# First cross attention: first pass a round further ahead, the copy of turned maxima shared by two engines, variance exponentials spaced out

## The edit

`LEAD` goes from 11 to 12, so three of the first rounds, not two, hold two rounds of the first pass. The second of two now stands after the values. The turn of the next group's maxima moves from behind the scores of a group's seventh round to the front of that round. Of the two copies per group, ScalarE keeps one and VectorE makes the other (group 0: both on ScalarE); the wait for them moves behind the mask products. The 8 exponentials on `cvar` come after every sixth item instead of every second (two items make a round), and GpSimd's order is adapted.

```diff
@@ -61,7 +61,7 @@
 ITEMS = GROUPS * CHUNKS
 UNITS = ITEMS // 2
 GUNITS = CHUNKS // 2
-START, LEAD = 9, 11
+START, LEAD = 9, 12
 P1_BANKS, P2_BANKS, PV_BANKS = (0, 1, 6), (2, 3, 4), (5, 7)
 CVAR_BANKS = (4, 5)
 
@@ -405,6 +405,15 @@
             engine.tensor_tensor(qblks[:, b], qTs[:, b * S:(b + 1) * S].unsqueeze(1).broadcast_to([P, 4, S]),
                                  hb8.unsqueeze(2).broadcast_to([P, 4, S]), ALU.mult).then_inc(st(f"qblks_{b}"), 1)
 
+        def neg_max(engine, n, halves_in, copied):
+
+            g, b = n // 2, n % 2
+            engine.wait_ge(st("nm_psum"), n + 1)
+            for j in halves_in:
+                r = slice(64 * j + MAX_ROWS, 64 * j + MAX_ROWS + 3)
+                copied(Q6[r, 2 * g:2 * g + 2, b, :],
+                       PS[r, nm_bank(n), 0:128].bitcast(BF16).rearrange("p (h q) -> p h q", h=2)).then_inc(st("nm_rows"), 1)
+
         def k6_sem(hp):
 
             return f"k6_{hp}" if hp < 2 else f"k6_{hp // 2 * 2}"
@@ -543,16 +552,25 @@
                 pool.wait_ge(st("nm_split"), 4 * n + 4)
 
             split_maxima(0)
-            for n in range(8):
-                if n == 4:
-                    split_maxima(1)
+            def context_scaled(n):
                 s = slice(n * 512, (n + 1) * 512)
                 pool.wait_ge(st("crs"), n + 1)
                 pool.tensor_tensor(ctxT[:, s], ctxT[:, s], cvar[:, n, :], ALU.mult).then_inc(st("cscale"), 1)
                 pool.wait_ge(st("cscale"), n + 1)
                 pool.tensor_scalar(ctxT[:, s], ctxT[:, s], W0("lnxw"), W0("lnxb"), ALU.mult, ALU.add)\
                     .then_inc(st("cn_ready"), 1)
-            for n in range(2, GROUPS):
+
+            context_scaled(0)
+            split_maxima(1)
+            context_scaled(1)
+            context_scaled(2)
+            split_maxima(2)
+            for n in (3, 4, 5):
+                context_scaled(n)
+            split_maxima(3)
+            context_scaled(6)
+            context_scaled(7)
+            for n in range(4, GROUPS):
                 split_maxima(n)
             ln(1)
 
@@ -673,25 +691,17 @@
                 log_var(n)
             act.wait_ge(st("cln"), 8)
 
-            def neg_max(n):
-                g, b = n // 2, n % 2
-                act.wait_ge(st("nm_psum"), n + 1)
-                for j in range(2):
-                    r = slice(64 * j + MAX_ROWS, 64 * j + MAX_ROWS + 3)
-                    act.activation(Q6[r, 2 * g:2 * g + 2, b, :],
-                                   PS[r, nm_bank(n), 0:128].bitcast(BF16).rearrange("p (h q) -> p h q", h=2), ACT.Copy)\
-                        .then_inc(st("nm_rows"), 1)
-            neg_max(0)
+            neg_max(act, 0, (0, 1), lambda o, i: act.activation(o, i, ACT.Copy))
             for i in range(ITEMS):
                 act.wait_ge(st("s2_ready"), i + 1)
                 if i >= 3:
                     act.wait_ge(st("pv_done"), i - 2)
                 act.activation(PT0[:, i % 3, :], PS[:, P2_BANKS[i % 3], :], ACT.Exp).then_inc(st("exp0"), 1)
-                if i % 2 and i // 2 < 8:
-
-                    act.activation(cvar[:, i // 2, :], cvar[:, i // 2, :], ACT.Exp, scale=-0.5).then_inc(st("crs"), 1)
+                if i % 6 == 5 and i // 6 < 8:
+
+                    act.activation(cvar[:, i // 6, :], cvar[:, i // 6, :], ACT.Exp, scale=-0.5).then_inc(st("crs"), 1)
                 if i % CHUNKS == CHUNKS - 3 and i // CHUNKS + 1 < GROUPS:
-                    neg_max(i // CHUNKS + 1)
+                    neg_max(act, i // CHUNKS + 1, (0,), lambda o, i: act.activation(o, i, ACT.Copy))
 
             act.wait_ge(st("oT_psum"), B)
             act.activation(oT.rearrange("p b n -> p (b n)"), PS[:, P1_BANKS[2], 0:B * P], ACT.Copy).then_inc(st("oT_ready"), 1)
@@ -1013,7 +1023,7 @@
                                    start=True, stop=True, tile_position=(64 * j, 0))
                 mm.then_inc(st("s1_ready"), 1)
 
-            def neg_max(n):
+            def turn_maxima(n):
                 pe.wait_ge(st("nm_split"), 4 * n + 4)
                 if n == 0:
                     reached(pe, "pv_clear")
@@ -1031,8 +1041,6 @@
                 g, b = n // 2, n % 2
                 if t == 1:
                     keep_busy(P2_BANKS[2], 4)
-                if cc == 0:
-                    pe.wait_ge(st("nm_rows"), 2 * n + 2)
                 if t >= 1:
                     pe.wait_ge(st("exp0"), 2 * t - 1)
                 banks = [PS[:, P2_BANKS[(2 * t + j) % 3], :] for j in range(2)]
@@ -1043,6 +1051,8 @@
                         pe.matmul(banks[j][s].rearrange("p (c h q) -> p c h q", c=2, h=2), identb[r, r],
                                   source[r, 2 * cc:2 * cc + 2, :].unsqueeze(2).broadcast_to([64, 2, 2, S]), start=True,
                                   stop=False, skip_group_check=True, tile_position=(64 * j, 64 * o))
+                if cc == 0:
+                    pe.wait_ge(st("nm_rows"), 2 * n + 2)
                 for q in range(2):
                     c = 2 * cc + q
                     for pp in range(2):
@@ -1082,7 +1092,7 @@
                     context_var(w - 1)
                 if w == 8:
                     context_var(7)
-            neg_max(0)
+            turn_maxima(0)
             reached(pe, "c16")
             reached(pe, "mt_ready")
             pe.wait_ge(L["ms"], 32)
@@ -1106,14 +1116,16 @@
             reached(pe, "o_zero")
             for t in range(UNITS):
                 n, cc = t // GUNITS, t % GUNITS
+                if cc == GUNITS - 2 and n + 1 < GROUPS:
+                    turn_maxima(n + 1)
                 if t + 1 < UNITS:
                     scores_T(t + 1)
-                for w in first_pass(t):
+                for w in first_pass(t)[:1]:
                     scores(w)
-                if cc == GUNITS - 2 and n + 1 < GROUPS:
-                    neg_max(n + 1)
                 values(2 * t)
                 values(2 * t + 1)
+                for w in first_pass(t)[1:]:
+                    scores(w)
 
                 if t == UNITS - 5:
                     pe.wait_ge(st("s1_used"), ITEMS)
@@ -1706,10 +1718,17 @@
             v.wait_ge(st("cvar"), 8)
             v.wait_ge(st("cln"), 8)
             v.memset(PS[:, PV_BANKS[0], :], 0.0).then_inc(mark("o_zero"), 1)
+            def maxima_rows(n):
+
+                neg_max(v, n, (1,), lambda o, i: v.tensor_copy(o, i))
+
             for w in range(START, UNITS):
                 first_maxima(w)
+                if w >= LEAD + GUNITS - 3 and (w - LEAD + 3) % GUNITS == 0:
+                    maxima_rows((w - LEAD + 3) // GUNITS)
                 if w >= GUNITS + LEAD + 3 and (w - LEAD - 3) % GUNITS == 0:
                     sums_out((w - LEAD - 3) // GUNITS - 1)
+            maxima_rows(GROUPS - 1)
             for n in range((UNITS - 1 - LEAD - 3) // GUNITS, GROUPS - 1):
                 sums_out(n)
 
```

## What the kernel has to compute

```python
q = (query @ Wq.T + bq).reshape(Bt, St, H, D).transpose(0, 2, 1, 3)
k = (key @ Wk.T + bk).reshape(Bt, -1, H, D).transpose(0, 2, 1, 3)
v = (value @ Wv.T + bv).reshape(Bt, -1, H, D).transpose(0, 2, 1, 3)
scores = jnp.einsum('bhqd,bhkd->bhqk', q, k) / math.sqrt(D)
scores = jnp.where(mask, scores, neg_inf)
attention = jax.nn.softmax(scores, axis=-1)
out = jnp.einsum('bhqk,bhkd->bhqd', attention, v)
...
# second cross attention: its context is layer-normalised first
(x - mu) * jax.lax.rsqrt(var + LN_EPS) * w + b
```

## Baseline

| | before |
|---|---|
| median of 3 runs | 538.33 us (537.64 to 539.53) |
| profiled execution: its time, its span | 540.31 us, 538.5 us |
| busy over the span | PE 90%, DVE 62%, ACT 57%, POOL 22% |
| TensorE clock granted over the span | 0.987 |
| 90 to 100 us (in the loop): busy of 10 us | PE 8.85, DVE 8.08, ACT 7.81, POOL 0.80 |
| copies of turned maxima (L681) | 16, 50.1 to 144.8 us |

### Profiler output for the unedited kernel

How to read it: one execution, slowest core, us unless ns; L and a number is a source line. 1 busy time by engine, 2 the same in 40 slices (tenths; PEclk the granted TensorE clock), 3 DMA queues, 4 the chain that set the end, 5 groups by cost and what they waited for, 6 DMA issues and landing times. The chain is left out here.

```text
span 538.5 us, 11670 instructions
## 1 busy us (share of the span) xinstructions
PE 482.6 (90%) x4631; PEld 291.7 (54%) x4641; DVE 335.9 (62%) x879; ACT 308.3 (57%) x603; POOL 116.2 (22%) x120
## 2 busy tenths in 40 slices
PE   5899888999899899989997799999978999778897
PEld 2642344444464566955553365765535557435796
DVE  3857888888504787857668765457666554483412
ACT  3766788777754554925756544538845455063452
POOL 3311750000001410134556000027730000111000
PEclk9999899999999899989999999999999999999999
DMA  8446444600000000000000000000000000530000
GB/s 325 114 110 125 101 97 106 235 3 2 2 2 1 1 2 1 3 0 1 1 0 1 0 2 1 2 1 0 2 0 1 1 2 1 233 138 1 1 1 11
DMA packets 4370, 21.99 MB, mean 41 GB/s; under 512 B 1086, under 2 KB 1606, under 8 KB 3286
## 3 DMA queue, kind: packets, MB, share of 16 engines
q1 hardware_dynamic: 4156, 20.72, 12.8%
q0 software_dynamic: 160, 0.52, 0.5%
HBM read 14.29 MB, written 0.13 MB: 27 GB/s over the span
## 5 line engine op out<-in xcount | busy, mean ns | idle before, releaser
L1686 DVE CUSTOM_DVE_ANT_0 mask<-PS,maskq 128x512 bf16<-128x512 f32 x128 | 83.1, 688 | 21.3 <-PE PS L1011 17.7
L689 ACT ACTIVATE mask<-PS 128x512 f32<-128x512 f32 x128 | 74.6, 597 | 21.4 <-PE PS L1051 16.0
L580 POOL TENSOR_TENSOR tiny<-tiny,halves 128x8 f32<-128x8 f32 x34 | 55.6, 1638 | 92.8 <-DVE tiny L1852 92.7
L1979 DVE CUSTOM_DVE_ANT_0 R<-PS,mask 128x512 f32<-128x512 f32 (+1 forms) x60 | 33.8, 608 | 29.0 <-PE PS L1357 28.8
L1357 PE MATMUL PS<-R 64*128 64x512 f32 (+1 forms) x160 | 39.0, 571 | 4.4 <-DVE tiny L1979 4.2
L1067 PE MATMUL PS<-mask,R 128*9 128x128 f32 x1024 | 41.9, 280 | 0.0
L832 ACT ACTIVATE R<-R,tiny 128x2176 f32<-128x2176 f32 x12 | 25.2, 2104 | 24.9 <-DVE tiny L1986 24.9
L1384 PE MATMUL PS<-R 128*64 128x128 f32 x544 | 38.5, 280 | 0.1
L1384 PEld LDWEIGHTS PS<-R 128*64 128x64 f32 x544 | 28.9, 136 | 17.3 <-ACT R L828 7.9
L770 ACT ACTIVATE R<-PS 128x512 f32<-128x512 f32 x34 | 20.3, 597 | 25.5 <-PE PS L1274 23.8
L1043 PE MATMUL PS<-R,c 64*64 64x512 bf16 x256 | 26.8, 407 | 8.9 <-ACT mask L689 8.0
(11 more groups left out here) (328 smaller groups left out, 922.1 us busy)
## 6 DMA issues: line engine op xcount, KB each, us to landing
R<-R SPq DMA_DIRECT2D x96, 64.0 KB
R<-in_w_dram SPq DMA_DIRECT2D x1, 4608.0 KB, 15.0
w<-in_w_dram SPq DMA_DIRECT2D x1, 2989.5 KB, 12.4
w_ctx<-in_ctxT_dram SPq DMA_DIRECT2D x4, 512.0 KB, 5.8
rows<-in_rows_dram SPq DMA_DIRECT2D x1, 996.0 KB, 12.3
c<-in_c_dram SPq DMA_DIRECT2D x1, 647.5 KB, 8.4
w<-in_c_dram SPq DMA_DIRECT2D x1, 576.0 KB, 8.8
R<-R POOLq DMA_DIRECT2D x2, 256.0 KB, 5.8
```

The source lines that it names most:

```text
L580: pool.tensor_tensor(rnk1[:, n % 2, :], ssk1[:, n % 2, :], halves[:, 0:8], ALU.pow).then_inc(st("krn"), 1)
L689: act.activation(PT0[:, i % 3, :], PS[:, P2_BANKS[i % 3], :], ACT.Exp).then_inc(st("exp0"), 1)
L1686: v.tensor_tensor_reduce(junk[:, i % 2, :], PS[:, P1_BANKS[i % 3], :], maskq[:, c * 512:(c + 1) * 512], 1.0, LOWEST, ALU.add, ALU.max, mx0 ...
L1979: v.tensor_tensor_reduce(SC[m % 6][:, k * 512:k * 512 + n], PS[:, 2 * (u % 2) + j, 0:n], mask1[:, pair // PAIRS1, k * 512:k * 512 + n], 1. ...
```

## Expected

The prediction took a ring of waits between ScalarE and TensorE, not either engine's total work, to bound the first cross attention's loop. Sum: 538.3 - 7.4 + 0.8 = 531.7 us, range 529.3 to 534.8.

## On the chip

Run time went down by 1.1%.

The changed kernel takes 532.87 us (median of 19 runs, 530.65 to 538.36) against 538.49 us before in the same comparison; the ratio is 0.9888, 95% interval 0.9864 to 0.9911, so about 6.0 us less, between 4.8 and 7.3; the medians differ by 5.6.

A forecast was written before the change was run, and what follows sets the result against it.

The forecast's parts named there:

- the bubble at the group boundaries: First cross attention's loop, seven group boundaries: rounds of 2.80 instead of 1.44 us; about 1.06 us saved at each, 7.4 us.
- ring of waits: First cross attention's loop: ScalarE and TensorE wait on each other, 1.44 us a round, ScalarE 1.24 busy and 0.20 waiting.
- The split of the maxima comes in time: At group boundaries: GpSimd's split ends at about 90.99 instead of 92.43, 0.5 us before the round that turns the maxima first.
- the risk named for a slower kernel: Late split holds TensorE ahead of the mask product; bubbles stay, doubled round and exponentials add: about 541 us, slower 0.04.
- What is left of a bubble: At each boundary 0.3 us stays: 0.2 from ScalarE's half copy, 0.1 from turns ahead of the mask product.
- The copy shared by two engines: At boundaries: ScalarE copies one half, 0.39 us against 0.20 us of slack, instead of 0.78; VectorE's half falls in its slack.
- The extra doubled round: Loop's start: one more doubled round, partly given back by values going before the second score; charged 0.5 us net.
- the variance exponentials: Eight of 0.62 us leave the doubled rounds where they were partly hidden; charged 0.3 us net, up to 0.16 us each.
- What follows the loop only moves.: Behind the first cross attention's loop: the rest only shifts in time, with no term in the sum.

The follow-up runs named there:

- five variants: Changed kernel, one edit each: both copies on ScalarE 536.0, first pass 11 ahead 537.19, turn behind scores 535.65, variance exponentials every second item 532.49, values behind scores 533.5 us.
- second trace of the kernel before: The kernel before, unedited, run once more for another trace of its loop: 539.73 us, span 537.9 us.

## Review

### Why the prediction was right, and which of its terms were off

The prediction was a gain of 6.6 us to 531.7 us, in a range of 529.3 to 534.8; measured were 532.87 us and a ratio of 0.9888, about 6.0 us (4.8 to 7.3).

- **The main cause: the bubble at the group boundaries.** The prediction saw the loop as a ring of waits of 1.44 us a round: the first exponential of a round on ScalarE, the next round's mask product and scores on TensorE, the next exponential. At each of seven boundaries between groups the next group's maxima are turned by TensorE and copied into the queries, which puts 1.36 us more on the ring. The prediction said that about 1.06 us of it would go: 7.4 us. In two traces of the kernel before, the two rounds at each boundary sum to 29.8 and 29.7 us over the seven; after the change they sum to 22.25, 7.4 us less. That is the cause of the measured gain, and it holds with each of three parts of the change undone alone: with both copies back on ScalarE the loop grew by 2.7 us, with the turn back behind the first pass's scores by 4.0 us, and with the first pass only 11 rounds ahead the boundaries grew by 5.3 us and the loop by 4.4 us. Each part is needed: undoing any one of them gives a large share of the gain back, since it leaves another wait on the ring. The wait for the copies, which now stands behind the mask product, was not put back alone; at the boundary at 112 us the two copies are done at 113.53 and 113.78, ahead of the mask product at 114.20, so there it holds nothing up.
- **The split of the maxima comes in time.** Predicted: half a microsecond before the turn needs it. Measured: 0.6 us before. With the first pass 11 rounds ahead it came too late, and TensorE stood 0.87 us with the mask product behind the turn; this was the risk named for a slower kernel, and the extra round ahead is what removes it. The Trainium skill, page "TensorE: Matmul & The Clock Gate", section "Step-by-step: what each phase is for", says that TensorE may pull weight loads forward while matmuls stay in program order. The trace agrees for the mask product, which passed the waiting turn at no boundary. It does not agree in every row: in both traces of the kernel before, where the multiplication by the values stands behind the turn, two of its matmuls are recorded some 0.04 us ahead of the turn's last two at all seven boundaries, and there the record decides.
- **What is left of a bubble.** Predicted: 0.3 us, of which 0.2 from the half copy on ScalarE and 0.1 from the turn ahead of the mask product. Measured: the two rounds at a boundary take 3.15 us against 2.88 for two plain ones, so 0.27 us are left. The round with the turn takes 1.61 us, 0.17 over a plain one, and the round with the copy 1.54, 0.10 over. That is no split by cause: ScalarE starts its copy at 113.15, right behind the exponentials that end at 113.12, and the next exponential right behind the copy, at 113.55, so the copy alone would have held that exponential nearly as long. How much each costs alone stays open. At one boundary an exponential of the side work (see below) stands next to the copy, and that pair took 3.61 us.
- **The copy shared by two engines.** Taking one of two copies from ScalarE gave 2.7 us over seven boundaries though ScalarE is busy only 57% of the span: 0.38 us on ScalarE and 0.30 us on VectorE stand in place of 0.78 us on one. The Trainium skill, page "Perfetto Trace Analysis", section "Optimizing Scalar/DVE Operations", says that where ScalarE or VectorE isn't saturated but causes bubbles on other engines, breaking up instructions may let work be completed sooner. Here no instruction was broken up; one of two went to the other engine. The trace agrees that the bubble goes when ScalarE's part of the work is done sooner.
- **The extra doubled round.** A doubled round, at the loop's start, holds two rounds of the first pass, which feeds VectorE's maxima; the change has three of them, not two, and puts the values ahead of the second score. Predicted: 0.5 us net, with the values' new place giving back part. Measured: one doubled round less makes the loop's first six rounds 1.00 us shorter, and the values put back behind both scores make them 0.59 us longer: 0.41 us net, if the two add. This term was about right.
- **The term that was too small: the variance exponentials.** These are eight exponentials of 0.62 us on ScalarE for the second cross attention's layer norm, side work that the change spaced out. Predicted: 0.3 us net, with at most 0.16 us for each. Measured: a round with one takes about 1.63 us instead of 1.44, so 0.19 for each, groups 2 to 7 lost 0.84 us in their first six rounds, and with the exponentials put back after every second item the loop was 0.58 us shorter. In the doubled rounds they are nearly free: with six of them in the first six rounds instead of two, these took 0.19 us more in all.
- **What the prediction did not have: a fall of TensorE's clock.** In both traces of the kernel before, the granted clock went to the lower of its two levels, 0.50 of full speed (1.2 instead of 2.4 GHz), for about 3.4 us at the start of the last group, right after the last boundary bubble, and that group took 14.0 us. In the changed kernel and all five variants the clock stayed at full speed there, and the group took 12.98 us: 1.0 us less of the loop. That the bubble brings the fall was not isolated, and the kernel as a whole kept none of it in these traces, as the next point shows.
- **The step that did not hold: "What follows the loop only moves."** From the loop's last mask product to the end, both traces of the kernel before take 378.6 us, with two falls of the clock in it; the changed kernel's takes 380.2 us, with three. Counted back from the end, 1.4 of these 1.5 us lie between 375 and 394 us, around its third fall (granted clock 0.83 over 390 to 400 us; the second trace of the kernel before has no fall behind 240 us). The five variants take 380.0 to 381.9 us there. The second trace of the kernel before and the trace of the changed one hold three falls each: one went from the loop, and one came behind it. That a gain of 1.0 us in the loop and a loss of 1.5 us behind it nearly cancel in the forecast's sum is luck.

Together, second trace of before against after: boundaries -7.42, first six rounds +0.21, groups 2 to 7 +0.84, last group -1.02, in all -7.39 us of the loop. With the 1.5 us behind the loop that is 5.8 us, close to the 5.6 between the medians. The spans of these two executions differ by 7.2 us because the changed one also began its loop at 50.80 us instead of 52.16; that start lies anywhere from 50.8 to 54.2 us in the traces of the variants, so it is no gain of the change. Nor do the falls make the gain: among executions with the same mean granted clock, at 0.990 eight of the kernel before (of the 25 timed beside the first variants) have a mean of 539.1 us and six of the changed one (of its 19) 533.6; at 0.997 two of the first have 537.4 and four of the second 531.7.

### What to carry to other kernels

Where a round is a ring through two engines, look at the rounds that take longer than the plain one, and at each link in them: a bubble may have its input late, its place in an in-order queue late, and its work on the wrong engine, all at once, and mending one only shows the next. Put side work where another engine sets the pace, not evenly: here the variance exponentials were cheaper crowded into the doubled rounds, which VectorE paces, than spaced out in rounds with 0.2 us of slack. When single times spread by 1%, measure parts of half a microsecond by the starts of one repeated instruction in the trace, and look behind the changed part too: here some of the loop's gain was lost there.

### What the runs showed of the hardware that was not expected

TensorE's clock fell at the same place of the program in both traces of the kernel before. From the windows view (stretch, length, busy us and instructions of each engine, granted TensorE clock, DMA), the second trace of the kernel before and then the changed kernel, each from the last boundary on:

```profile
144.00:145.00 1.00, 0.14 (x6) 0.00 (x0) 0.00 (x0) 0.95 (x3) 0.00 (x0) 1.00 0.00 0
145.00:146.00 1.00, 0.72 (x12) 0.49 (x12) 0.00 (x0) 0.63 (x2) 0.00 (x0) 0.80 0.00 0
146.00:147.00 1.00, 1.00 (x22) 0.44 (x16) 0.00 (x0) 0.69 (x2) 0.00 (x0) 0.50 0.06 16
```

```profile
136.00:137.00 1.00, 0.98 (x26) 0.63 (x28) 0.30 (x1) 0.95 (x3) 0.00 (x0) 1.00 0.00 0
137.00:138.00 1.00, 0.79 (x22) 0.27 (x14) 0.00 (x0) 0.99 (x2) 0.00 (x0) 1.00 0.06 16
```

Before the fall TensorE was busy 0.14 us of the microsecond from 144 to 145; in the changed kernel no such microsecond is there, and the clock stays at 1.00. Earlier boundaries of the kernel before have the same wait of 1.15 us and no fall, so the wait alone does not bring it; at the last one the rounds just before also run without a first pass. In the ten microseconds ahead of the fall that wait is TensorE's longest. During the fall the mask products take 0.64 us instead of 0.41. In the kernel before's first trace another fall, from about 57 to 60 us, cost 1.37 us in the first group; the second trace and all others are without it.

The falls behind the loop come at different places. In the second trace of the kernel before they are at 183 to 187 and 234 to 238 us, in the changed kernel at 223 to 227, 237 to 241 and 390 to 394 us, each for about 3.4 us. The third, in a stretch where TensorE is busy 7.64 of 10 us:

```profile
390.00:400.00 10.00, 7.64 (x28) 3.19 (x28) 5.95 (x24) 2.20 (x2) 0.00 (x0) 0.83 0.00 0
```
